# Moving five more of a sequence's state inputs from VectorE to GpSimd, with the scan's decay earlier in ScalarE's order and B ahead of side work at five more units on TensorE

**Profiler page.** One profiled execution on the slowest core, in us unless ns is written; L12 is line 12 of the kernel. 1 busy time (PEld: TensorE's weight loads), 2 busy tenths in 40 slices (PEclk: granted clock), 3 DMA queues, 4 the chain that ended last, 5 costly groups with the idle time before them and its releaser, 6 DMA issues.

```text
span 2327.1 us, 34388 instructions
## 1 busy us (share of the span) xinstructions
PE 1901.1 (82%) x10872; PEld 1379.3 (59%) x10872; DVE 2053.7 (88%) x1868; ACT 1524.5 (66%) x3026; POOL 1755.0 (75%) x836
## 2 busy tenths in 40 slices
PE   6687888878787888868598897987989889899785
PEld 3455656555565656545376675766766666666664
DVE  3499898999999898997898998988989899898994
ACT  4657574756657574754758667686776876768553
POOL 0578787888878787887867878778687787877864
PEclk8898998989898998988799898998989989899797
DMA  1344544544444544444466656665566765766672
GB/s 45 127 154 140 171 157 145 172 163 160 153 164 138 172 154 147 166 154 154 152 211 230 205 187 222 211 231 191 194 220 213 232 196 189 226 207 224 199 246 98
DMA packets 193981, 414.05 MB, mean 178 GB/s; under 512 B 21312, under 2 KB 105600, under 8 KB 193792
## 3 DMA queue, kind: packets, MB, share of 16 engines
q1 hardware_dynamic: 187744, 402.46, 52.2%
q0 software_dynamic: 4096, 8.40, 1.2%
q10 hardware_dynamic: 1952, 0.87, 0.1%
HBM read 387.14 MB, written 24.51 MB: 177 GB/s over the span
## 4 chain that ended last, share of the span: by engine, by line
PE 32%; issue 23%; POOL 21%; DVE 14%; ACT 9%; DMA 1%; ACTq 0%; POOLq 0%; DVEq 0%; SPq 0%
POOL weighted L993 13%; PE y_ps L938 7%; PE side_ps L493 6%; DVE b_ps L971 5%; DVE hs L986 5%; PE b_ps L920 3%; PE side_ps L392 3%; PE side_ps L500 2%; PE side_ps L382 2%; POOL decay L897 1%; POOL dt L1034 1%; PE side_ps L538 1%; PE side_ps L1061 1%; PE side_ps L546 1%; POOL u L1025 1%
## 5 line engine op out<-in xcount | busy, mean ns | idle before, releaser
L993 POOL TENSOR_TENSOR weighted<-hs,c_sb 128x1024 f32<-128x1024 f32 x512 | 1230.0, 2406 | 439.0 <-DVE hs L986 357.9
L986 DVE TENSOR_TENSOR_SCAN hs<-decay,b_ps 128x1024 f32<-128x1024 f32 x480 | 1095.7, 2283 | 20.9 <-DVE b_ps L971 0.5
L971 DVE TENSOR_TENSOR b_ps<-u,b_ps 128x1024 f32<-128x1024 f32 x480 | 581.5, 1211 | 87.5 <-PE b_ps L920 72.4
L938 PE MATMUL y_ps<-ident,weighted 128*128 128x128 f32 x4096 | 596.3, 294 | 17.2 <-POOL weighted L993 15.7
L938 PEld LDWEIGHTS y_ps<-ident,weighted 128*128 128x128 f32 x4096 | 527.4, 153 | 104.9 <-issue 30.6
L954 ACT ACTIVATE decay<-dt,A 128x1024 f32<-128x1024 f32 x480 | 548.2, 1145 | 45.9 <-DVE hs L986 43.3
L920 PE MATMUL b_ps<-parts,spread 96*128 96x512 bf16 x960 | 318.7, 416 | 173.1 <-DVE hs L986 159.5
L920 PEld LDWEIGHTS b_ps<-parts,spread 96*128 96x128 bf16 x960 | 83.1, 103 | 276.3 <-DVE hs L986 166.4
L493 PE MATMUL side_ps<-xnT,conv_mm 128*128 128x512 f32 x512 | 237.7, 608 | 0.8 <-ACT xl L606 0.8
L606 ACT ACTIVATE xl<-side_ps,conv_b 128x512 f32<-128x512 f32 x64 | 44.0, 687 | 191.8 <-PE side_ps L493 191.8
L493 PEld LDWEIGHTS side_ps<-xnT,conv_mm 128*128 128x128 f32 x512 | 96.2, 196 | 102.6 <-issue 97.2
(11 more groups left out here) (174 smaller groups left out, 2962.9 us busy)
## 6 DMA issues: line engine op xcount, KB each, us to landing
c_sb<-bc_rows SPq DMA_DIRECT2D x512, 512.0 KB, 3.9
expert<-in_experts SPq DMA_DIRECT2D x120, 578.0 KB, 4.0
decay<-bc_rows SPq DMA_DIRECT2D x32, 512.0 KB, 5.2
block_x<-sorted_x SPq DMA_DIRECT2D x120, 64.0 KB, 2.4
sorted_y<-block_y SPq DMA_DIRECT2D x120, 64.0 KB, 2.2
x_tok<-in_x SPq DMA_DIRECT2D x8, 512.0 KB, 4.1
x_back<-in_x SPq DMA_DIRECT2D x8, 512.0 KB, 5.7
x<-x_back SPq DMA_DIRECT2D x8, 512.0 KB, 3.4
```

Source lines behind the costliest of these rows:

```text
L938: mm = pe.matmul(y_ps[:, cols], weighted[third(kr)][:, cols], ident[:, :], is_transpose=True, start=(layer == 1 and n == 0 and j % 4 == 0) ...
L971: dve.tensor_tensor(b_ps[k % 2][:, :], u[:, c, :], b_ps[k % 2][:, :], ALU.mult).then_inc(inject_ready, 1)
L986: dve.tensor_tensor_scan(hs[third(k)][:, :], decay[k % 4][:, :], b_ps[k % 2][:, :], 0.0, ALU.mult, ALU.add)\
L993: pool.tensor_tensor(weighted[third(k)][:, :], hs[third(k)][:, :], c_sb[k % 4][:, :], ALU.mult)\
```

**Timings so far.**

- time, median of 3 runs (lowest to highest): 2332.49 us (2326.32 to 2335.84)
- the profiled execution: time / span: 2328.96 us / 2327.1 us
- granted TensorE clock, mean of the span: 0.904
- VectorE (DVE) busy: 2053.7 us, 88%
- TensorE (PE) busy: 1901.1 us, 82%
- GpSimd (POOL) busy: 1755.0 us, 75%
- ScalarE (ACT) busy: 1524.5 us, 66%
- DMA, mean of the span: 178 GB/s

**Task.**

```python
def step(h, inp):                       # scan over the 1,024 tokens
    x_t, dt_t, B_t, C_t = inp
    dA = jnp.exp(dt_t[:, :, None] * A[None])
    h = h * dA + dt_t[:, :, None] * B_t[:, None, :] * x_t[:, :, None]
    y = jnp.einsum('bin,bn->bi', h, C_t)
    return (h, y)
...
xn = _layernorm(x)
s = _L0_attn_ref(xn, ...)               # conv, silu, projections, scan, gate, out projection
g = _silu(_L0_ffn_ref(xn, ...))         # 16 experts, the best 4 of each token
x = x + s * g
xn = _layernorm(x)
s = _L1_attn_ref(xn, ...)               # the same kind of scan, with a layernorm behind it
g = _silu(_L1_ffn_ref(xn, ...))         # 8 experts of 512, the best one of each token
return x + s * g
```

**Modification.**

- Units whose inject POOL makes: in a first-layer sequence 7, 11, 19, 23, 27 and 31 (before: 7, 11, 15 and 19), in a second-layer sequence 7, 15 and 19 (before: none). Over 8 sequences of each layer that is 72 units instead of 32; each of them has no B matmul and no inject on VectorE.
- ScalarE's decay for such a unit comes first in its step, ahead of the step's side work; before, it came behind it.
- TensorE issues B ahead of the side work also in step 4 of the bodies that prepare a first-layer sequence, and in steps 17, 22 and 23 of the others; the expert blocks' matmuls of step 22 go behind B too.
- One of POOL's two operations that split B and C into bf16 parts moves from step 21 to 22 (first layer) and from 25 to 26 (second).

```diff
-        AFTER_B = [{0, 1, 2, 3, 13, 15, 17, 19, 21, 23, 25}, {0, 1, 3, 8, 14, 15, 16, 22}]
-        BLOCKS_AFTER_B = {14, 15, 20, 21}
+        AFTER_B = [{0, 1, 2, 3, 4, 13, 15, 17, 19, 21, 23, 25}, {0, 1, 3, 8, 14, 15, 16, 17, 22, 23}]
+        BLOCKS_AFTER_B = {14, 15, 20, 21, 22}
...
-        MID, LOW = (0, 2 * NS), (2 * NS, 4 * NS)
+        MID, LOW, S_LOW = (0, 2 * NS), (2 * NS, 4 * NS), (22, 26)
...
-        POOL_UNITS = (7, 11, 15, 19)
+        POOL_UNITS = ((7, 11, 19, 23, 27, 31), (7, 15, 19))
 
         def by_pool(k, layer):
 
-            return layer == 0 and k in POOL_UNITS
+            return layer is not None and k in POOL_UNITS[layer]
 
         def own_count(g, k, layer):
 
-            n = len(POOL_UNITS)
-            if layer == 0:
-                return g * (UNITS - n) + (k + 1) - len([m for m in POOL_UNITS if m <= k])
-            return g * UNITS + (k + 1) - SEQS * n
+            n, more = len(POOL_UNITS[layer]), SEQS * (len(POOL_UNITS[0]) - len(POOL_UNITS[1]))
+            return g * (UNITS - n) + (k + 1 - len([m for m in POOL_UNITS[layer] if m <= k]) - (more if layer else 0))
...
-            if k in (S_REST[layer], S_REST[layer] + 2) and B[1] >= 0:
+            if k in (S_REST[layer], S_LOW[layer]) and B[1] >= 0:
...
-            if k == S_REST[layer] + 2:
+            if k == S_LOW[layer]:
                 pool.wait_ge(mid_ready, g + 1)
...
             def body(g, like):
                 for k in range(UNITS):
+                    act_pool_decay(act, g, k, like % 2, layer_at(like))
                     if layer_at(like) == 1:
                         act_blocks(act, (g, like), g - SEQS, k)
...
-                    act_pool_decay(act, g, k, like % 2, layer_at(like))
                     act_core(act, g, k, like % 2, like)
```

More of the change, by code:

```diff
@@ L854, in c_count, with pool_done, pool_count @@
             return 16 * (g * (UNITS // 4) + k // 4 + 1)
-        POOL_UNITS = (7, 11, 15, 19)
+        POOL_UNITS = ((7, 11, 19, 23, 27, 31), (7, 15, 19))
         def by_pool(k, layer):
-            return layer == 0 and k in POOL_UNITS
+            return layer is not None and k in POOL_UNITS[layer]
         def own_count(g, k, layer):
-            n = len(POOL_UNITS)
-            if layer == 0:
-                return g * (UNITS - n) + (k + 1) - len([m for m in POOL_UNITS if m <= k])
-            return g * UNITS + (k + 1) - SEQS * n
-        def pool_count(g, k):
-            return g * len(POOL_UNITS) + POOL_UNITS.index(k) + 1
+            n, more = len(POOL_UNITS[layer]), SEQS * (len(POOL_UNITS[0]) - len(POOL_UNITS[1]))
+            return g * (UNITS - n) + (k + 1 - len([m for m in POOL_UNITS[layer] if m <= k]) - (more if layer else 0))
+        def pool_done(g, k, layer):
+            n, more = len(POOL_UNITS[layer]), SEQS * (len(POOL_UNITS[0]) - len(POOL_UNITS[1]))
+            return g * n + (len([m for m in POOL_UNITS[layer] if m <= k]) + (more if layer else 0))
+        def pool_count(g, k, layer):
+            return pool_done(g, k, layer)
         pool_inject = decay[3]
@@ L893, in pool_inject_of @@
                 c = kp // NS
-                if kp == POOL_UNITS[0]:
+                if kp == POOL_UNITS[layer][0]:
                     pool.wait_ge(u_ready, g + 1)
-                pool.wait_ge(b_row_in, 16 * pool_count(g, kp))
+                pool.wait_ge(b_row_in, 16 * pool_count(g, kp, layer))
                 pool.tensor_tensor(pool_inject[:, :], u[:, c, :], pool_inject[:, :], ALU.mult).then_inc(pool_inject_ready, 1)
@@ L977, in dve_scan @@
                 at_least(dve, weighted_ready, third_used(g, k))
-                dve.wait_ge(pool_inject_ready, pool_count(g, k))
-                dve.wait_ge(pool_decay_ready, pool_count(g, k))
+                dve.wait_ge(pool_inject_ready, pool_count(g, k, layer))
+                dve.wait_ge(pool_decay_ready, pool_count(g, k, layer))
                 dve.tensor_tensor_scan(hs[third(k)][:, :], b_ps[k % 2][:, :], pool_inject[:, :], 0.0, ALU.mult, ALU.add)\
```

**After the run.** The kernel now needs 1.9% more time.

The changed kernel takes 2377.62 us (median of 4 runs, 2375.7 to 2379.6) against 2334.16 us: ratio 1.019, 95% interval 1.0174 to 1.0207. It is 1.9% slower. The forecast was 2297 us.

What follows compares the result with a forecast made beforehand. VectorE, busy 88% of the span, was taken to set the pace. Gains of 18 + 8 + 22 = 48 us, less 12 us for late POOL results, left 36 us: 2297 us predicted, range 2268 to 2325.

Steps and rivals of the forecast that it cites:

- the term for the new units: POOL's added injects: 18 us gained over 8 second-layer sequences at 15 and 19, 8 us in the first layer.
- The two multiplies of 2.4 us: POOL's weighting and inject: ready 4.8 us after the end of the scan two before, where VectorE needs 3.5 us.
- unit 7 neutral: Second layer, unit 7: no side work between the scans, so the scan waits 1.3 us and the move gains nothing.
- unit 15 a gain of 1.1 us: Second layer, unit 15: VectorE's output sums, over 1 us, lie between the scans, so the move gains about 1.1 us.
- losing part of the first layer's gain: First layer, unit 31: POOL is loaded with softplus work there, which loses part of the gain; first-layer total 8 us.
- Side work on VectorE between two scans: Moving an inject to POOL pays where VectorE has such work: second layer 15 and 19, about 1.1 us each.
- a fixed cost of each new unit: Follow-up runs' rival, not in the original forecast: any new POOL unit costs about 1.8 us per body; no chance given.
- The idle 3.36 us of POOL at unit 26: First layer: POOL's pause at unit 26 was to let unit 27 gain about 1 us.
- Unit 23: First layer, new POOL unit 23: a gain of half of about 1 us.
- unit 15 could be dropped without loss: First layer: taking unit 15 away from POOL costs almost nothing.
- B ahead of side work: TensorE's earlier B removes waits at units 5 (first layer), 18 and 24 (second): 44 us in all, half counted, 22 us.
- What the forecast kept back: 12 us taken off the 48 us gain for waits for late POOL results at the bodies' ends, leaving 36.

**Why the prediction was wrong.**

**The main cause.** Giving POOL 40 more injects costs 74 us: with the old units and the new orders the kernel takes 2305.3 us (ratio 0.9874), with the new units 2377.6 us (ratio 1.0190). Each inject saves VectorE 1.21 us, but VectorE then stands before the scan for POOL's result: it idles 149.4 us before 72 scans, 133.2 of them put down to POOL, where it was 33.8 us before 32. At most of the new units POOL works through its own operations in order and comes to the inject late; at one of them, unit 19 of the second layer, it is the row of B that is late.

**The step that failed** was the term for the new units, forecast as a gain of 26 us (18 in the second layer, 8 in the first). The two multiplies of 2.4 us, 4.8 us from the end of the scan two before, were right as a floor: with eight gathers per body taken from POOL, the wait before unit 7's scan fell from 4.40 to 1.52 us, close to 4.8 - 3.5. The error was to let that time run from the scan's end, when it runs from POOL's start. The trace of the kernel before shows how late POOL is. Here it is ahead of unit 31 of a first-layer body, with VectorE's scan 29:

```profile
735.96 2.29 DVE L986 TENSOR_TENSOR_SCAN hs<-decay,b_ps 128x1024 f32<-128x1024 f32 x1
...
739.04 2.35 POOL L1025 TENSOR_TENSOR u<-dt,xl 128x1024 f32<-128x1024 f32 x1
741.36 5.75 POOL L993 TENSOR_TENSOR weighted<-hs,c_sb 128x1024 f32<-128x1024 f32 x2
```

Scan 29 ended at 738.25, and POOL began its weighting at 741.36, 3.1 us later. The same reading, POOL's lag (start of the weighting less end of the scan) as a mean over 8 bodies, gives 3.0 us at unit 29 of the first layer, and 2.4 us at unit 5 and 4.0 us at unit 13 of the second. With 4.8 us on top, the injects of 31, 7 and 15 could be ready only 7.8, 7.2 and 8.8 us behind the scan; VectorE came there after 7.5, 5.0 and 5.9 us, its own inject included. The forecast called unit 7 neutral and unit 15 a gain of 1.1 us, while these rows had both as losses of 2 us and more. Measured, their steps grew by 2.8 and 1.6 us. At unit 31, which the forecast had as losing part of the first layer's gain, the rows of before show a loss of 0.3 us only, and its step grew by 3.3: POOL's lag at unit 29 was 5.1 us in the changed kernel instead of 3.0. It was 5.1 us too with unit 31 given back and 27 kept, and 3.0 with the old units, so the lag grew by the injects moved just before it.

**Side work on VectorE between two scans** was the forecast's test of where the move pays. It isn't enough. Unit 15 of the second layer has such work, but POOL issues scatters in steps 9 to 12, ahead of its weighting of unit 13: alone it costs 14 us. Unit 19 has it too and POOL is on time, but SyncE, which stood for an expert block's result, issued B's row 6.9 us after the scan that it waits for, and what VectorE gained afterwards it lost in a wait for TensorE at unit 27: alone it costs 17 us. The two costs are nearly alike, 1.8 to 2.1 us in each body, and the times alone would fit a fixed cost of each new unit as well. Against that stands the run without the gathers, in which the same units cost 31 us less.

**The idle 3.36 us of POOL at unit 26** of the first layer was read as room for unit 27. Unit 23's inject and the split, moved one step on, used it before, and in the changed kernel POOL had no pause there: unit 27 waited 1.8 us in most bodies and its step grew by 0.7 us. Unit 23 gained 0.35 us and unit 15 could be dropped without loss, as forecast.

**B ahead of side work** was forecast at 22 us. With the old units, all changes of order together gave 29 us (ratio 0.9874, 0.9853 to 0.9895), but most of that is another term. VectorE's waits for B fell from 72.4 to 63.3 us only, 9 us in all. As means over 8 bodies the wait at unit 5 of the first layer fell from 1.58 to 0.98 us, and in the second layer that at unit 18 from 1.08 to 0.32, at 23 from 0.68 to none and at 24 from 2.01 to 1.39; 0.87 us came new at unit 25. (The diff moves B at units 5, 18 and 24, and the expert blocks alone at 23: four units.)

More came from the moved split, which the forecast's sum left out. These are POOL and VectorE ahead of unit 27 of a second-layer body in the kernel before:

```profile
1559.89 2.13 POOL L1017 TENSOR_TENSOR parts<-u,mid 32x1024 bf16<-32x1024 f32 x1
1562.10 2.37 POOL L1034 TENSOR_TENSOR dt<-dt,sp_e 128x1024 f32<-128x1024 f32 x1
...
1564.50 2.84 DVE L825 TENSOR_SCALAR dt<-dt 128x1024 f32<-128x1024 f32 x1 [2.10 <-POOL dt L1034]
```

And in the same body with the old units and the new orders:

```profile
1546.04 2.37 POOL L1037 TENSOR_TENSOR dt<-dt,sp_e 128x1024 f32<-128x1024 f32 x1
...
1550.81 2.46 POOL L1020 TENSOR_TENSOR parts<-u,mid 32x1024 bf16<-32x1024 f32 x1
...
1548.44 2.85 DVE L825 TENSOR_SCALAR dt<-dt 128x1024 f32<-128x1024 f32 x1
```

The split stood ahead of a product (`dt`) for which VectorE's clip waited; moved one step on, it comes behind. VectorE's waits ahead of this clip fell from 25.1 to 10.7 us, 14 us, and unit 27's step from 7.99 to 5.97 us. In the second layer's bodies the wait at unit 27 is also gone where TensorE's and ScalarE's orders are the old ones and only the units and the split are new, so what ended it is what the two runs share, the moved split. Beside the late injects the two engines' orders gave 7 us at most. What each of the changes of order is worth in time by itself was not measured.

**What the forecast kept back** for late POOL results, 12 us at the ends of the bodies, was the right mechanism but a sixth of its size and in one of its places: of the units' 74 us, 39 came back when unit 31 of the first layer and unit 7 of the second were given back to VectorE, and 31 when POOL was rid of the gathers; the two overlap, as both end the wait at unit 7. How the rest is shared among 15, 19, 23 and 27 in company was not isolated, as lateness moves on from one to the next.

The Trainium skill, GPSIMD Engine Reference, section "Elementwise — side-by-side cycle accounting", gives a two-input fp32 add on GpSimd as 1.96 times as long as on VectorE. By that rule the trace agrees: 2.37 to 2.40 us against 1.21 us for a 128 x 1024 multiply, 1.96 to 1.98 times as long. The forecast had that price right; what it left out was POOL's place in time.

**What to carry to other kernels.**

Before an operation is moved to a second engine that works in order, read that engine's lag at the very place: when it starts on its last input, less when that input was ready. The moved result comes at lag plus its work, and the move pays only where the first engine would come later than that. The lag has to be read with the other moved operations added: at unit 31 it grew from 3.0 to 5.1 us by the injects moved ahead of it. An average share of 75% busy, or one pause elsewhere in the body, says nothing on it; and an operand that has to be fetched needs the same reading of its DMA queue. If orders and loads are changed together, undo one of them: here one half was worth a gain of 1.3% and the other a loss of 3.2%. And look in the trace for where a gain came from: about half of this one lay in a wait that the forecast didn't price.

**What the runs showed of the hardware.**

VectorE's clip of 128 x 1024 (TENSOR_SCALAR) takes 0.69 us or up to 2.84 us, by what POOL does. In the kernel before, twice in one body, POOL's and VectorE's rows:

```profile
1564.43 2.36 POOL L993 TENSOR_TENSOR weighted<-hs,c_sb 128x1024 f32<-128x1024 f32 x1
1564.50 2.84 DVE L825 TENSOR_SCALAR dt<-dt 128x1024 f32<-128x1024 f32 x1 [2.10 <-POOL dt L1034]
...
1586.97 0.69 DVE L825 TENSOR_SCALAR dt<-dt 128x1024 f32<-128x1024 f32 x1 [1.32 <-POOL dt L1034]
1587.06 2.82 POOL L993 TENSOR_TENSOR weighted<-hs,c_sb 128x1024 f32<-128x1024 f32 x1
```

Where POOL's multiply starts first, VectorE ends 0.55 us behind POOL's end; where VectorE starts first, it takes 0.69 us and POOL's multiply takes 2.82 instead of 2.36. The scans and the injects with one operand in PSUM show nothing of it (2.27 to 2.29 and 1.20 to 1.23 us throughout). The Trainium skill, SBUF — State Buffer, section "Who interferes with whom", says that VectorE in its two-port modes and GpSimd hold a shared pair of ports for a whole instruction, and that the one that issues first gets it. By that rule the trace agrees, both ways round; that the clip runs in such a mode is not shown here. These meetings don't explain the loss: VectorE's busy time fell by 56.8 us in the changed kernel, by more than the 48.4 us of the injects that it lost.
